# Attention loop: TensorE's score, max and value work in an order read from tables

### Which function is being tuned?

```python
qkv = jnp.einsum('bte,fe->btf', query, in_proj_weight).reshape(b, t, 3, H, D)
...
q = q / math.sqrt(D)
scores = jnp.einsum('bhqd,bhkd->bhqk', q, k)
...
scores = jnp.where(causal[None, None], scores, jnp.float32(-jnp.inf))
attn = jax.nn.softmax(scores, axis=-1)
out = jnp.einsum('bhqk,bhkd->bhqd', attn, v)
...
x = x + 0.5 * _L0_ffn_ref(_layernorm(x, axis=-1), ...)
x = x + _L0_attn_ref(_layernorm(x, axis=-1), ...)
x = x + 0.5 * _L0_ffn_ref(_layernorm(x, axis=-1), ...)
```

### What does the change do?

The order of heads of the score tiles goes from 1, 0, 2, 3 to 1, 3, 0, 2. The units of maxima come in a new order with one parity to each, and query block 3 makes four units of one bank instead of two of two (20 units instead of 18). A unit can begin at any of the four banks but the last, so PSUM is one tensor. The max tiles run 16 tiles ahead. Two tables say how many max tiles have been issued before each score tile, and after how many max tiles and before which score tile each value product comes. The transpose of the maxima and ScalarE's copies of the outputs move to set places. The first group keeps an order like the old one. The last step's maxima of a group that doesn't exist go from 6 units to 9.

```diff
-S_ORDER = (1, 0, 2, 3)
+S_ORDER = (1, 3, 0, 2)
-AHEAD = 3
...
+UNITS = UnitOrder([unit_of((7, 0)), unit_of((5, 1), (1, 1)), unit_of((3, 0)), unit_of((6, 1), (0, 1)),
+                   unit_of((3, 1)), unit_of((6, 0), (0, 0)), unit_of((6, 3), (0, 3)), unit_of((4, 1), (2, 1)),
+                   unit_of((4, 3), (2, 3)), unit_of((5, 0), (1, 0)), unit_of((3, 3)), unit_of((3, 2)),
+                   unit_of((6, 2), (0, 2)), unit_of((7, 1)), unit_of((7, 2)), unit_of((5, 2), (1, 2)),
+                   unit_of((4, 0), (2, 0)), unit_of((7, 3)), unit_of((5, 3), (1, 3)), unit_of((4, 2), (2, 2))])
...
+MAX_LEAD = 16
+MAX_UNITS_LEAD = 9
+VALUE_LAG = 2
+MAX_BEFORE = [17, 17, 18, 19, 19, 21, 23, 24, 25, 27, 28, 28, 30, 30, 32, 32, 34, 34, 35, 36, 37, 39, 39, 39, 41, 42, 42,
+              43, 45, 45, 47, 47, 50, 50, 50, 52, 52]
+VALUES_AT = [(3, 19), (6, 22), (9, 26), (15, 32), (21, 37), (24, 40), (27, 43), (30, 46), (36, 52)]
+OUT_HIGH_AT, OUT_LOW_AT = 6, 21
...
-TURN_SLOT = NSLOT - AHEAD
-TURN_TILE = TURN_SLOT * GH + GH - 1
+TURN_TILE = 27
...
-            def max_tile(g, t):
-                u = t // 2
+            def max_tile(g, order, t):
                 if t == 0:
                     pe.wait_ge(stacked[g.buf], g.turn(STACK, STACK))
-                if not (g.first and u < 2):
-                    pe.wait_ge(m_read, g.at(2 * NUNIT, banks_read(u - 2, t % 2)))
-                ahead.pe_unit_tile(pe, qs[g.buf], ks[g.buf], u, t % 2, m_bank[t % MB])
+                pe.wait_ge(m_read, g.at(TILES, t - MB + 1))
+                ahead.pe_unit_tile(pe, qs[g.buf], ks[g.buf], order, t, m_bank[t % MB])
...
             def step(g, last):
-                def maxima(s, n):
-                    if not last:
-                        t = (s + AHEAD) * GH + n + 1
-                        if t < TILES:
-                            max_tile(g.next(1), t)
+                lead, product = MAX_LEAD, 0
+                for t in range(TILES + 1):
+                    while True:
+                        if product < NSLOT and VALUES_AT[product][0] == t and (last or VALUES_AT[product][1] == lead):
+                            lagging_values(g, product)
+                            product += 1
+                        elif lead < MAX_BEFORE[t] and not last:
+                            leading_max(g, lead)
+                            lead += 1
                         else:
-                            max_tile(g.next(2), t - TILES)
-
-                for s in range(NSLOT):
-                    for n in range(GH):
-                        maxima(s, n)
-                        score_tile(g, s, n, last)
-                        if n == GH - 2:
-                            event(g, s)
-                            if s == TURN_SLOT and not last:
-                                turn_m(g.next(1))
+                            break
+                    if t == TURN_TILE and not last:
+                        turn_m(g.next(1))
+                    if t < TILES:
+                        score_tile(g, t // GH, t % GH, last)
```

More of the change, by code:

```diff
@@ L89, in unit_of @@
 def unit_of(*tiles):
-    pieces, reads, at = [[], []], [], 0
+    pieces, reads, at = [[] for _ in range(sum(i + 1 for i, _ in tiles) * P // BANK)], [], 0
     for i, h in tiles:
@@ L97, in unit_of @@
             at += w
-    assert at == 2 * BANK and all(sum(p[3] for p in bank) == BANK for bank in pieces)
+    assert at == len(pieces) * BANK and all(sum(p[3] for p in bank) == BANK for bank in pieces)
+    assert len({h % 2 for _, h in tiles}) == 1
     return pieces, reads
-UNITS = ([unit_of((5, h), (1, h)) for h in range(GH)] + [unit_of((4, h), (2, h)) for h in range(GH)] +
-         [unit_of((6, h), (0, h)) for h in range(GH)] + [unit_of((3, s), (3, s + 2)) for s in range(2)] +
-         [unit_of((7, h)) for h in range(GH)])
@@ L105, with __init__ @@
[L105 to L108, removed]
+class UnitOrder:
+    def __init__(self, units):
+        self.units = units
+        self.start = [sum(len(pieces) for pieces, _ in units[:u]) for u in range(len(units) + 1)]
+        self.place = [(u, k) for u, (pieces, _) in enumerate(units) for k in range(len(pieces))]
+        assert self.start[-1] == TILES
+        assert sorted((i, h) for _, reads in units for i, h, *_ in reads) == [(i, h) for i in range(KT) for h in range(GH)]
@@ new lines @@
+UNITS_0 = UnitOrder([unit_of((5, h), (1, h)) for h in range(GH)] + [unit_of((4, h), (2, h)) for h in range(GH)] +
+                    [unit_of((6, h), (0, h)) for h in range(GH)] + [unit_of((7, h)) for h in range(GH)] +
+                    [unit_of((3, s), (3, s + 2)) for s in range(2)])
+UNITS = UnitOrder([unit_of((7, 0)), unit_of((5, 1), (1, 1)), unit_of((3, 0)), unit_of((6, 1), (0, 1)),
[3 more added lines that the diff above has]
+                   unit_of((4, 0), (2, 0)), unit_of((7, 3)), unit_of((5, 3), (1, 3)), unit_of((4, 2), (2, 2))])
@@ new lines @@
+assert all(UNITS.start[u] % 4 < 3 for u, (pieces, _) in enumerate(UNITS.units) if len(pieces) == 2)
+MAX_LEAD = 16
[5 more added lines that the diff above has]
+OUT_HIGH_AT, OUT_LOW_AT = 6, 21
+assert UNITS.start[MAX_UNITS_LEAD] <= MAX_LEAD and MAX_UNITS_LEAD >= 2
@@ L121 @@
 SB, MB = 3, 4
-UNITS_AHEAD = AHEAD * GH // 2
-TURN_SLOT = NSLOT - AHEAD
-TURN_TILE = TURN_SLOT * GH + GH - 1
+TURN_TILE = 27
 class Arena:
@@ L393 @@
 FIRST = _First(0)
-def banks_read(u, half=1):
-    return 2 * u + half + 1
 class Ahead:
@@ L429, in load, with pe_unit_tile @@
                     sp.dma_start(dst[row:row + D, :, :].bitcast(F32), src[half]).then_inc(sem, 16)
-    def pe_unit_tile(self, pe, qs, ks, u, half, bank):
-        for i, h, k0, w, off in UNITS[u][0][half]:
+    def pe_unit_tile(self, pe, qs, ks, order, t, bank):
+        u, k = order.place[t]
+        for i, h, k0, w, off in order.units[u][0][k]:
             last = pe.matmul(bank[:, off:off + w], qs[head_rows(h, SROWS), h // 2, i * P:(i + 1) * P],
@@ L436, in pe_unit_tile, with dve_unit @@
         last.then_inc(self.m_tile, 1)
-    def dve_unit(self, dve, buf, u, pair):
-        for i, h, off, w in UNITS[u][1]:
-            ins = dve.tensor_tensor_reduce(self.junk[:, u % 2, off:off + w], pair[:, off:off + w], self.mask[:, 2 * BANK - w:2 * BANK],
+    def dve_unit(self, dve, buf, order, u, banks):
+        pieces, reads = order.units[u]
+        done = 0
+        for n, (i, h, off, w) in enumerate(reads):
+            ins = dve.tensor_tensor_reduce(self.junk[:, u % 2, off:off + w], banks[:, off:off + w], self.mask[:, 2 * BANK - w:2 * BANK],
                                            1.0, 0.0, ALU.add, ALU.max, self.pm[:, buf, head_place(h), i:i + 1])
-            ins.then_inc(self.m_read, 2 // len(UNITS[u][1]))
+            free = (off + w) // BANK if n < len(reads) - 1 else len(pieces)
+            if free > done:
+                ins.then_inc(self.m_read, free - done)
+                done = free
     def pool_mask(self, pool):
@@ L728, in maximum @@
                 if u >= 2:
-                    dve.wait_ge(ahead.m_read, banks_read(u - 2))
+                    dve.wait_ge(ahead.m_read, 2 * u - 2)
                 hold.dve(dve, 4 + u % 4)
-                ahead.dve_unit(dve, 0, u, unit_pair(u))
+                ahead.dve_unit(dve, 0, UNITS_0, u, unit_pair(u))
             def step(c, prev, nxt):
@@ L855, in max_unit @@
                 elif u < 4:
-                    pe.wait_ge(ahead.m_read, banks_read(u - 1))
+                    pe.wait_ge(ahead.m_read, 2 * u)
                 else:
-                    pe.wait_ge(ahead.m_read, banks_read(u - 2))
+                    pe.wait_ge(ahead.m_read, 2 * u - 2)
                 for half in range(2):
-                    ahead.pe_unit_tile(pe, ahead.qs[0], ahead.ks[0], u, half, unit_pair(u)[:, half * BANK:(half + 1) * BANK])
+                    ahead.pe_unit_tile(pe, ahead.qs[0], ahead.ks[0], UNITS_0, 2 * u + half, unit_pair(u)[:, half * BANK:(half + 1) * BANK])
             def step(c, prev, nxt, prev_first=False):
@@ L896, in _ @@
             max_unit(2)
-            pe.wait_ge(ahead.m_read, banks_read(1))
+            pe.wait_ge(ahead.m_read, 4)
             ln2.pe_transpose(pe, NCHUNK - 1, ident)
@@ L904, in _, with stage_b @@
                 max_unit(u)
-def stage_b(nc, psum, pairs_of_banks, const, scratch, ahead, chunk):
+def stage_b(nc, psum, banks_of, const, scratch, ahead, chunk):
     ident, _, zero, *_, hold = const
@@ L910, in stage_b @@
         ar = Arena(nc, ctx, hold)
-        s_bank, o_bank, m_bank, m_pair = psum[0:SB], psum[SB], psum[SB + 1:], pairs_of_banks[2:]
+        s_bank, o_bank, m_bank = psum[0:SB], psum[SB], psum[SB + 1:]
         more = range(ahead.GROUPS, NBUF)
@@ L1115, in exp @@
                 for n, h in enumerate(S_ORDER):
[L1116 to L1120, removed]
-                        if s == TURN_SLOT and not last:
-                            out_m(g.next(1))
+                    if s * GH + n == OUT_HIGH_AT and not g.first:
+                        out_o(g.next(-1), 1)
```

(78 more changed lines are left out.)

### What does the profiler show before the change?

How to read it: one execution, slowest core, us unless ns; L and a number is a source line. 1 busy time by engine, 2 the same in 40 slices (tenths; PEclk the granted TensorE clock), 3 DMA queues, 4 the chain that set the end, 5 groups by cost and what they waited for, 6 DMA issues and landing times. The chain is left out here.

```text
span 1312.6 us, 36531 instructions
## 1 busy us (share of the span) xinstructions
PE 1236.5 (94%) x9331; PEld 832.4 (63%) x9331; DVE 1105.0 (84%) x3904; ACT 920.9 (70%) x1858; POOL 436.5 (33%) x843
## 2 busy tenths in 40 slices
PE   5999999997999999999999999999999996799996
PEld 5888888875555555555555555555555552699996
DVE  5788888867999999999999999999999994467775
ACT  3766666630787888888888888887888887356664
POOL 3333333301222322322322322322322222577772
PEclk8999999986899999999999999999999999799999
DMA  3555655882564564664664664664654753556651
GB/s 117 189 220 220 220 220 220 226 262 77 78 111 83 103 106 82 105 105 82 108 101 83 108 101 86 108 98 89 108 95 94 105 93 112 182 174 195 198 167 65
DMA packets 121853, 173.74 MB, mean 132 GB/s; under 512 B 44012, under 2 KB 71788, under 8 KB 121804
## 3 DMA queue, kind: packets, MB, share of 16 engines
q1 hardware_dynamic: 121816, 173.30, 56.4%
HBM read 96.08 MB, written 76.02 MB: 131 GB/s over the span
## 5 line engine op out<-in xcount | busy, mean ns | idle before, releaser
L441 DVE CUSTOM_DVE_ANT_0 junk<-banks,mask 128x768 bf16<-128x768 f32 (+7 forms) x1036 | 727.0, 753 | 9.1 <-issue 9.0
L1125 ACT ACTIVATE b_probs<-banks 128x512 f32<-128x512 f32 x1152 | 597.5, 609 | 133.3 <-PE banks L1230 129.2
L1249 PE MATMUL banks<-b_probs,b_vx 128*32 128x512 f32 (+3 forms) x3072 | 308.2, 496 | 4.3 <-ACT b_o L1110 1.9
L1230 PE MATMUL banks<-qs,ks 50*128 50x512 f32 (+3 forms) x1056 | 308.3, 390 | 0.8 <-ACT b_probs L1125 0.4
L434 PE MATMUL banks<-ks,qs 48*128 48x512 f32 (+3 forms) x1056 | 283.2, 389 | 13.8 <-DVE pm L441 11.4
L434 PEld LDWEIGHTS banks<-ks,qs 48*128 48x128 f32 x1056 | 171.7, 192 | 153.8 <-DVE pm L441 125.7
L166 POOL TENSOR_TENSOR hold_pool<-zero 128x1 f32<-128x1 f32 x192 | 37.4, 195 | 586.3 <-ACT b_probs L1125 441.4
L1230 PEld LDWEIGHTS banks<-qs,ks 50*128 50x128 f32 x1056 | 166.6, 187 | 26.9 <-ACT b_probs L1125 21.0
L1085 POOL TENSOR_SCALAR_AFFINE_SELECT b_probs<-b_probs 128x512 f32<-128x512 f32 x256 | 158.9, 639 | 0.0
L1230 PE MATMUL banks<-b_qs,b_ks 50*128 50x512 f32 (+2 forms) x480 | 142.6, 386 | 0.2
L1249 PEld LDWEIGHTS banks<-b_probs,b_vx 128*32 128x32 f32 x3072 | 70.6, 108 | 108.9 <-issue 82.4
(11 more groups left out here) (121 smaller groups left out, 1908.6 us busy)
## 6 DMA issues: line engine op xcount, KB each, us to landing
scr_qk<-a_qk SPq DMA_DIRECT2D x64, 512.0 KB, 3.0
qs<-scr_qk SPq DMA_DIRECT2D x132, 128.0 KB, 4.5
ks<-scr_qk SPq DMA_DIRECT2D x132, 128.0 KB, 5.1
scr_o<-b_o SPq DMA_DIRECT2D x64, 256.0 KB, 2.4
b_qs<-scr_qk SPq DMA_DIRECT2D x66, 128.0 KB, 4.0
b_ks<-scr_qk SPq DMA_DIRECT2D x66, 128.0 KB, 4.4
scr_x<-a_x SPq DMA_DIRECT2D x16, 512.0 KB, 2.7
scr_v<-a_v SPq DMA_DIRECT2D x16, 512.0 KB, 3.6
```

The costliest lines, as they stand in the source:

```text
L441: ins = dve.tensor_tensor_reduce(self.junk[:, u % 2, off:off + w], pair[:, off:off + w], self.mask[:, 2 * BANK - w:2 * BANK], 1.0, 0.0, AL ...
L1125: act.activation(probs[:, PROB_BUF[s], h, :], score_bank(g, t, last)[:], ACT.Exp).then_inc(p_ready, 1)
L1230: done = pe.matmul(score_bank(g, t, last)[:, off:off + w], ks[g.buf][head_rows(h, SROWS_M), h // 2, j * P:(j + 1) * P], qs[g.buf][head_row ...
L1249: last = pe.matmul(o_bank[2 * D * h:2 * D * (h + 1), col:col + w], vx[g.buf][:, j, h, :], probs[:, PROB_BUF[src], h, off:off + w], start=( ...
```

### How long did it take before?

| | |
|---|---|
| time, three runs (us) | 1311.9, 1318.59, 1362.53; median 1318.59 |
| the profiled execution's span (us) | 1312.6 |
| busy of the span | TensorE 94%, VectorE 84%, ScalarE 70%, GpSimd 33% |
| mean granted TensorE clock | 0.968 |
| max reductions, VectorE, line 441 | 1036, 727.0 us busy |
| exponentials, ScalarE, line 1125 | 1152, 597.5 us busy |
| score tiles, TensorE, line 1230 | 1536 matmuls |
| max tiles, TensorE, line 434 | 1555 matmuls |
| value products, TensorE, line 1249 | 3072 matmuls |

### Did it help?

The edit cost 5.3% of the run time.

The changed kernel took 1383.69 us (median of four runs, 1377.92 to 1389.39) against 1315.32 us (median of four runs, 1311.9 to 1362.53): the ratio is 1.0532, with a 95% interval from 1.0496 to 1.0567. The ratio goes by fast runs alone, and the run of 1362.53 us, a slow one, isn't among them. The kernel became slower by about 70 us, where 20 us less had been forecast. The profiled execution has a span of 1387.6 us beside 1312.6 us.

What follows compares the result with a forecast made beforehand. The prediction took TensorE's cadence to bound the attention loop, with VectorE the limit after the change. About 22 us recovered and 2 us for the longer lead made 20 us less than 1318.59 us: about 1298 us, range 1281 to 1318 us.

Steps and rivals of the forecast that it cites:

- the lead of 16 tiles: Start of the attention loop: 16 instead of 13 tiles ahead of the first score, costing about 2 us once.
- the order of row halves limits TensorE: Attention loop: VectorE mostly waits for TensorE, whose cadence is 2.65 us: 1.65 us for tiles and 1.00 us for values.
- four pairs at 0.33 us: TensorE's cadence in the loop: four full max and score pairs take 1.32 us; nine cadences give up 3.0 us a group.
- 0.7 of the 1.33 us: VectorE's idle time per group in the loop: about 0.7 us of 1.33 us recovered, 22 us over 31 groups.
- What TensorE and VectorE are busy with: Attention loop: both nearly full, busy for 197.28 and 189.06 us in 200 us.
- the 24.4 us of a group: Attention loop: one group of 36 exponentials takes 24.4 us.
- the small cost of two more memsets: Each group of the loop: two more memsets of 0.06 us cost little, as they run beside the reads.
- The ceiling: Attention loop: most that can be won is VectorE's idle 1.33 us in each of 31 groups, 41 us.
- The strongest way to the other side: Loop: uneven order leaves two more lone 0.43 us tiles per group, 27 us more, about 1345 us; slower by over 2%: 0.09.

### Why was the prediction wrong?

The prediction expected about 20 us less, 1298 us, from a better order of TensorE's tiles. The kernel took 1383.69 us against 1315.32 us. The range was missed, and so was the direction.

**The main cause, which the prediction left out: the loads.** The prediction took the lead of 16 tiles for a cost of 2 us once, at the start of the loop. But the lead also sets when the queries and keys of the group after next are first read. Before, they had landed 0.9 to 2.4 us ahead of their first use, 1.35 us in the median; the new tables ask for them about 2 us sooner. TensorE then waited for the loads in nearly every group and, after most of these waits, ran at 1.2 GHz for some 3.4 us. That is the step that failed: the prediction put what a longer lead asks of the loads at nothing, and it cost 58 us in 27 groups. With the units turned so that the same order needed the loads four max tiles later, the kernel took 1317.73 us; with the order and lead kept and half of each load left out, 1319.46 us; and the kernel before with nothing but its lead raised from 13 to 17 tiles took 1414.23 us. So nearly the whole loss, 66 of 70 us, goes when the loads are in time.

**How the loss divides.** Over 27 groups, 350.92 to 1066.33 us of the trace, the changed kernel takes 26.50 us a group; with the loads in time the same order takes 24.36 us. That is 27 x 2.14 = 58 us. In these groups TensorE stood 24 times at the first max tile of a group, 0.34 to 1.72 us, together 22 us (three of these stands, 3.6 us, the profile puts down to VectorE's last read, though the last load landed only 0.12 us ahead of each). Behind 21 of the 24 stands the granted clock fell to half; in the three groups without a stand it didn't fall. From 350 to 1076 us it was at half for 71.6 us, summed from windows of 4 us. The 58 us less the 22 us of standing leave 36 us for the slow clock, half of the 71.6 us: of the two, the clock is the larger part. With five extra matmuls in place of the wait a group took 26.18 us, 49 us more than 24.36 us in 27 groups. The matmuls cost 27 x 0.95 = 26 us there, and the waits for loads that were left, by now of the weight load behind the extra matmuls, 9 us. That leaves 14 us for the falls, with the clock at half for 44.4 us: a third of that time and not half. So falls cost time also where the waits are mostly gone, but what one costs isn't the same in every kernel. The Trainium skill, "TensorE: Matmul & The Clock Gate", section "Terms", puts the penalty at the time throttled times the missing share of the clock. The changed kernel agrees with it, 36 us of 71.6 us at half; the kernel with extra matmuls, 14 of 44.4 us, stays below it.

The same page, section "HAM oscillation — how this bites in real kernels", describes a matmul kernel that waits for a DMA before every tile, about 3 to 5 us each time, and so loses its clock again and again. This trace agrees in kind, but with shorter waits: 0.34 to 1.72 us, and a fall behind 21 of 24.

**Where the expected gain went.** The prediction held that the order of row halves limits TensorE, that four pairs at 0.33 us would save 3 us a group, and that VectorE would win back 0.7 of the 1.33 us that it idles in each. With the loads in time the new order takes 24.36 instead of 24.45 us: it wins 0.09 us, 2.8 us over 31 groups. VectorE's idle time ahead of a unit stays at 9.8 us in 200 us, against 9.9 us before. The groups of the kernel with its units turned, 600 to 800 us:

```profile
L186 DVE MEMSET hold_dve<- 128x1 f32 x164 | 9.7, 59 | 9.8 <-PE banks L453 7.1 <-DVE pm L462 0.6
```

The waits of its weight loads in the same stretch (us in total, times, longest us):

```profile
PEld banks L453 <- DVE pm L462: 26.0, 42, 0.8
...
PEld banks L1249 <- ACT b_probs L1148: 13.7, 25, 0.8
```

Its waits for VectorE to free a max bank fell from 44.5 to 26.0 us in 200 us, and its waits for ScalarE to free a score bank rose from 5.7 to 13.7 us. So part of TensorE's waiting moved from one engine to the other, and both kinds are still there with the new order. The prediction took the distance of one pair, 0.33 us, for the rate of the whole group. Four pairs in a row can keep it: with the units turned, four max tiles start at 701.78, 702.12, 702.42 and 702.71 us and the value product behind them at 703.02 us. But the six pairs from 704.01 to 706.89 us take 0.48 us each. That the 0.7 us a group was mis-sized, in truth 0.09 us, is shown; that the banks are what holds the rest is argued from these waits, and no run changed the number of banks.

**What held.** What TensorE and VectorE are busy with, the 24.4 us of a group and the small cost of two more memsets were read rightly: the memsets' busy time rose from 8.7 to 9.7 us in 200 us, and a group without a wait or a fall takes 24.36 us. The ceiling, VectorE's whole idle time of 1.33 us a group, was far from reached, so no run tests it. The strongest way to the other side, two more lone tiles a group and 1345 us, named a mechanism that the runs didn't show: with the loads in time the order costs nothing in the loop.

**The ends.** With its units turned so that the loads are in time, the kernel is still 4 us slower than the one before, and in its profiled execution, which took 6.6 us more than its median, 9.9 us. These lie at the ends of the loop, which the transposes of the maxima, one a group, mark. The first group takes 29.72 instead of 25.65 us, and the stretch behind the last transpose 241.2 instead of 231.5 us. The granted clock is lower in both. The windows of these two stretches, the kernel before and then the one with its units turned:

```profile
321.97:347.61 25.64, 24.61 (x140) 14.18 (x140) 22.82 (x85) 15.04 (x29) 4.23 (x10) 0.68 0.55 74
1081.10:1312.60 231.50, 195.07 (x1559) 176.18 (x1555) 145.78 (x485) 130.13 (x287) 134.96 (x173) 0.94 0.50 155
```

```profile
320.95:350.67 29.72, 29.14 (x139) 17.30 (x140) 23.36 (x87) 15.34 (x29) 4.23 (x10) 0.55 0.40 64
1081.37:1322.50 241.13, 202.32 (x1559) 180.75 (x1555) 145.96 (x488) 131.03 (x288) 134.35 (x173) 0.90 0.48 149
```

Time by clock is 17.4 us before and 16.3 us after in the first group, and 218 and 217 us behind the last transpose. So the lower clock is enough for most of the difference, an estimate as if TensorE set the pace throughout; why the clock is lower there stays open. It isn't the profiled execution alone: over the whole kernel the median of the granted clock was 0.964 in eight executions with the units turned and 0.968 in thirteen of the kernel before. In the changed kernel the same two stretches have a clock of 0.55 and 0.90 too. The prediction's 2 us for the longer start was too small, and it left out the end. At the end VectorE's wait for the first reciprocals' load is 17.5 us in the changed kernel, 12.7 us with the units turned and 9.9 us before; that the maxima of a group that doesn't exist, nine, seven and six units ahead of the reciprocal, delay it is argued, not shown.

### What carries over to other kernels?

A lead between engines is also a deadline for the loads: before raising it, find when the last byte lands and when it is first read, and count the margin in the same units as the lead. In the kernel before, the margin was 1.35 us in the median, of a 24.45 us group, and nothing on the page showed it, since a load that is in time leaves no wait. Where TensorE is nearly full, price a wait with what its clock does afterwards: here 22 us of standing went with 36 us lost to a slow clock.

### What did the runs show of the hardware that was not expected?

Short waits were followed by a fall of the clock, and their length didn't decide it. In the changed kernel the granted clock fell to half behind waits of 0.34, 0.49 and 0.52 us, and stayed at 1.00 behind waits of 0.56, 0.61 and 1.07 us. What else decides it stays open.

A fall also came without a wait: in the kernel with extra matmuls, five of them, all on one row half, ran from 891.35 us on, the group's last load landed at 892.2 us beside them so that neither the matmul nor its weight load waited, and the clock went to half while the last of them ran. From TensorE's timeline and the windows of 1 us of that kernel:

```profile
891.11 0.40 PE L1254 MATMUL banks<-qs,ks 50*128 50x512 f32 x1
891.35 1.33 PE L1230 MATMUL banks<-ks,qs 48*128 48x512 f32 x5
892.35 0.62 PE L1254 MATMUL banks<-qs,ks 50*128 50x512 f32 x1
892.52 0.58 PE L453 MATMUL banks<-b_ks,b_qs 48*128 48x512 f32 x1
```

```profile
891.00:892.00 1.00, 1.00 (x6) 0.79 (x6) 1.00 (x6) 1.00 (x3) 0.00 (x0) 1.00 1.34 170
892.00:893.00 1.00, 1.00 (x5) 0.44 (x4) 0.86 (x5) 0.39 (x1) 0.12 (x1) 0.78 0.86 298
893.00:894.00 1.00, 1.00 (x9) 0.20 (x8) 0.11 (x1) 0.00 (x0) 0.62 (x2) 0.50 0.00 0
```

TensorE's busy share reads 1.00 before the fall and through it, and in another group of the same kernel (at 944.62 us) five such matmuls, also without a wait, were followed by no fall.
